# Halving the steps of an attention block, with new bank rings and orders in the other stages

### What does this kernel compute?

```python
# x: (4, 1024, 256), 16 heads of 16
qkv = x @ Wqkv.T
(pf, _), _ = jax.lax.scan(step, (params0, mom0), (Kc, Vc))   # 8 chunks: gradient steps of a small memory MLP
mem_tok = _mem_read(Q, pf)
tokens = jnp.concatenate([P, mem_tok, x], axis=1)            # 16 + 1024 + 1024 tokens
q, k, v = split(tokens @ Wqkv_attn.T)
scores = where(causal, q @ k.T / sqrt(16), -1e9)
o = softmax(scores) @ v
y = gelu(o @ Wo.T @ ffW1.T + ffb1) @ ffW2.T + ffb2
out = y[:, 16 + 1024:, :]
x = layernorm(x + out * _mem_read((out @ Wqkv.T)[..., :D], pf))
h = silu(tlin(x, w1)) * tlin(x, w2)                          # ternary weights, hidden 1024
h = gelu(tlin(h, h1)); h = gelu(tlin(h, h2))
x = layernorm(x + tlin(h, w3))
```

### What does the change do?

In attention, each block becomes: first pair of scores, two maxima, first part of the values, second pair of scores, two maxima, second part of the values. PLACES goes from 3 to 2. Where the values come in one part, the second pair of scores and its maxima follow it. In the projections, a ring over five banks replaces the padded plan; the test for inexact weights ("any") moves behind tile 2, the first turn of the maxima behind tile 6, and the first scores stand among the 12 maxima that are left, two after each pair of scores. In the mixing stage the banks are shifted, two inverses of the sums are taken elsewhere, and the last tile's r, mean and var stand among the groups of the first feed-forward layer, whose input is loaded and cut earlier; the large weights get tiles of their own and are loaded in three steps, the first of them earlier.

```diff
-PLACES = 3
+PLACES = 2
...
-                    for pair in range(GROUP // PAIR):
+
+                    def scores_and_maxima(pair):
                         after, x = divmod(b + AHEAD, BLOCKS_UNIT)
                         if not (after and last):
                             slot_free(u, SLOT_OF[("scores", x, pair)], last)
                             scores(u + after, par ^ after, x, pair)
                         maxima(b, pair)
-                    values(u, par, b, lambda: maxima(b, 2))
+
+                    scores_and_maxima(0)
+                    values(u, par, b, lambda: scores_and_maxima(1))
 
             pe.sem_inc(pv_done, NP_SLOTS // 2)
-            turn_max(None, 0)
-            for e in range(EARLY_END, MAX_START):
-                max_entry(0, 0, e)
...
             for b in range(AHEAD):
                 for pair in range(GROUP // PAIR):
                     if b:
                         pe.wait_ge(exp_done, 2 * (b - 1) + pair + 1)
...
                     scores(0, 0, b, pair)
+                    for _ in range(2):
+                        max_entry(0, 0, rest.pop(0))
+            for e in rest:
+                max_entry(0, 0, e)
...
+                if i == TURN_AFTER:
+                    ring_free(i, "turn")
+                    turn_into(first_nt_ps, 0)
                 if i == F1_AFTER:
+                    pe.wait_ge(any_ready, 1)
+                    ring_free(i, "any")
+                    nc.tensor.matmul(ps[0:1, PROJ_RING.bank(i, "any"), 0:1], ones[:, 0:1], any_inexact[:, :], start=True, stop=True).then_inc(proj_ready, 1)
...
-                first_layer(-1, 0, MEAN_AT)
-                skip(-1, FFN_MEAN, FFN_MEAN + 1)
-                first_layer(-1, MEAN_AT, KF)
+                pe.wait_ge(x1_lo, 1)
+                for m in range(KF):
+                    if m == MEAN_AT:
+                        skip(-1, FFN_MEAN, FFN_MEAN + 1)
+                    weighted(-1, f"u{m}", x1_p)
+                    if m == 0:
+                        mix_steps("r")
+                    if m == 1:
+                        mix_steps(("mean",))
+                    if m == 3:
+                        mix_steps(("var",))
+                    weighted(-1, f"w{m}", x1_p)
...
-                    if 0 < i < NT - 1 and m in (1, 5):
-                        invert_sums(i + 1, 2 + m // 4)
+                    if 0 < i < NT - 1 and m == 0:
+                        invert_sums(i + 1, 2)
...
                     mix_low(kind, i, m, [t[:, 0, :] for t in hz_p], z_full)
+                    if i + 2 < NT:
+                        invert_sums(i + 2, 3)
```

More of the change, by code:

```diff
@@ L59, with __init__ @@
 class BankPlan:
-    def __init__(self, owners, slots, banks=8, names=None):
-        self.owners, self.banks, self.names = owners, banks, names or range(banks)
+    def __init__(self, owners, slots, banks=8):
+        self.owners, self.banks = owners, banks
         assert slots % banks == 0 and len(owners) == slots
@@ L73, in bank @@
     def bank(self, slot):
-        return self.names[slot % self.banks]
+        return slot % self.banks
     def ready(self, i, slot):
@@ L102, with __init__, bank, ready @@
 PROJ = ["q0", "q1", "kx0", "kx1", "z", "vx0", "vx1", "km0", "km1", "vm0", "vm1"]
[L104 to L109, removed]
+F1_AFTER, TURN_AFTER = 2, 6
+class Ring:
+    def __init__(self, steps, reader, banks):
+        self.steps, self.banks = steps, banks
+        self.at = {x: n for n, x in enumerate(steps)}
+        self.readers = [reader(x) for x in steps]
+    def bank(self, *x):
+        return self.banks[self.at[x] % len(self.banks)]
+    def ready(self, *x):
+        return sum(r != "turn" for r in self.readers[:self.at[x] + 1])
+    def given(self, *x):
+        n = self.at[x]
+        return self.readers[n], self.readers[:n + 1].count(self.readers[n])
+    def before(self, *x):
+        n = self.at[x] - len(self.banks)
+        return self.given(*self.steps[n]) if n >= 0 else None
+def proj_order():
+    out = []
+    for i in range(NT):
+        out += [(i, name) for name in PROJ]
+        out += [(i, "any")] if i == F1_AFTER else []
+        out += [(i, "turn")] if i == TURN_AFTER else []
+    return out
+PROJ_RING = Ring(proj_order(), lambda x: x[1] if x[1] in ("any", "turn") else "act" if x[1].startswith("vx") else "dve", (0, 1, 2, 3, 7))
+EARLY_FROM, EARLY_SLOTS = F1_AFTER + 1, range(1, 9)
+PROJ_HI = [n for n in PROJ if not n.startswith("v")]
 SUB = TILE // 2
@@ L427, in build @@
         sb = sb_in(ctx)
-        x1_p, a_p = (parts(n, k) for n, k in (("x1", KD), ("a", KF)))
+        x1_p = parts("x1", KD)
+        ffw_lo_p = [sb(f"ffw_lo_p{n}", [P, KF, P], F32R) for n in range(2)]
+        a_p = parts("a", KF)
         act_u = sb("act_u", [P, 2, TILE])
@@ L500, in build @@
         nt_ps = [sc_ps[SLOT_OF[("turn", ti, None)] % 2][:, 0, :] for ti in range(HALVES)]
+        first_nt_ps = ps[:, PROJ_RING.bank(TURN_AFTER, "turn"), :]
         po_ps = ps[:, 7, :]
@@ L698, in load_v, with store_neg @@
                 sp.dma_start(v_in[:, :, :], v_units[bass.ds(u, 1)].rearrange("o p t n -> (o p) t n")).then_inc(v_loaded, 16)
+            def store_neg(u, ti, par):
+                sp.wait_ge(negT_copied, HALVES * u + ti + 2)
+                for hl in range(GROUP):
+                    first = HEAD_ROWS * (hl % 2) + CONST
+                    sp.dma_start(q_stack[par][first:first + COMB + 1:COMB, hl // 2, ti * TILE:(ti + 1) * TILE].bitcast(F32),
+                                 neg_row[2 * hl:2 * hl + 2, :].bitcast(F32)).then_inc(neg_stored[ti], 16)
             for half in range(HALVES):
@@ L801, in _, with load_rest @@
                     load_x(i + 1)
[L802 to L810, removed]
+            def load_rest(n):
+                first, last = ((AT_H1, AT_H2), (AT_H2, AT_W3), (AT_W3, AT_W1))[n]
+                sp.dma_start(ffw_rest["ghd"[n]][:, :, :].bitcast(F32), ffw_dram[0][:, :, first:last]).then_inc(rest_loaded[n], 16)
+            sp.wait_ge(mix_ready, MIX_AT[("o", NT - 1, KD - 1)] + 1)
+            load_rest(0)
             def load_x1(i):
@@ L1068, in after, with read_out, ring_free @@
                 pe.wait_ge(done[e], n)
+            def read_out(reader, n):
+                if reader == "turn":
+                    pe.wait_ge(negT_copied, n + 1)
+                else:
+                    pe.wait_ge(done[reader], n)
+            def ring_free(*x):
+                if PROJ_RING.before(*x):
+                    read_out(*PROJ_RING.before(*x))
             def max_entry(cycle, par, e):
@@ L1079, in take_max, with turn_into @@
                                  start=True, stop=True).then_inc(max_ready, 1)
+            def turn_into(dst, half):
+                pe.wait_ge(neg_ready, 2 * half + 2)
+                for qt in range(TILE // P):
+                    mm = nc.tensor.transpose(dst[0:2 * GROUP, qt * P:(qt + 1) * P], neg[:, qt, :, :].rearrange("p h c -> p (h c)"), ident[:, :])
+                mm.then_inc(negT_ready, 1)
             pe.sem_inc(negT_ready, 1)
-            pe.sem_inc(proj_ready, plan.used)
             for i in range(NT):
@@ L1088, in group @@
                     slot = PROJ.index(name)
[L1089 to L1090 removed]
+                    ring_free(i, name)
                     for at, terms in pairs:
                         for k, (w, x) in enumerate(terms):
[L1093 removed]
+                            mm = nc.tensor.matmul(ps[:, PROJ_RING.bank(i, name), at], w, x, start=k == 0, stop=k == len(terms) - 1)
                     mm.then_inc(proj_ready, 1)
@@ L1129, in _ @@
                         mm.then_inc(f1_ready, 1)
[L1132 to L1137, removed]
             def slot_free(u, i, last=False):
@@ L1151, in turn_max @@
             def turn_max(u, ti):
[L1153 to L1159, removed]
+                slot_free(u, SLOT_OF[("turn", ti, None)])
+                turn_into(nt_ps[ti], HALVES * (u + 1 - ti) + ti)
             def scores(of, par, b, pair):
@@ L1230, in unit @@
                         maxima(b, pair)
-                    values(u, par, b, lambda: maxima(b, 2))
+                    scores_and_maxima(0)
+                    values(u, par, b, lambda: scores_and_maxima(1))
             pe.sem_inc(pv_done, NP_SLOTS // 2)
-            turn_max(None, 0)
-            for e in range(EARLY_END, MAX_START):
-                max_entry(0, 0, e)
+            last_of = {PROJ_RING.bank(*x): x for x in PROJ_RING.steps[-len(PROJ_RING.banks):]}
+            rest = list(range(EARLY_END, MAX_START))
             for b in range(AHEAD):
@@ L1240, in _ @@
                         pe.wait_ge(exp_done, 2 * (b - 1) + pair + 1)
-                    elif score_ps(0, pair) is sc_ps[SLOT_OF[("turn", 0, None)] % 2]:
-                        pe.wait_ge(negT_copied, 2)
+                    else:
+                        first = PAIR * (SLOT_OF[("scores", b, pair)] % 2)
+                        for bank in range(first, first + PAIR):
+                            read_out(*PROJ_RING.given(*last_of[bank]))
```

(84 more changed lines are left out.)

166 lines of the change are left out of this document (67 added, 99 removed).

### What does the profiler show before the change?

The page is one execution under the profiler, slowest core; times in us unless marked ns, Lnnn a source line. Parts: engine busy times, 40 slices in busy tenths (PEclk is TensorE's granted clock), DMA queues, the critical chain, the costliest instruction groups (busy, mean ns, idle before and its releaser), DMA issues. The chain is left out here.

```text
span 2593.6 us, 41900 instructions
## 1 busy us (share of the span) xinstructions
PE 2458.1 (95%) x15862; PEld 1476.5 (57%) x15862; DVE 1661.2 (64%) x3236; ACT 1482.5 (57%) x1921; POOL 242.2 (9%) x332
## 2 busy tenths in 40 slices
PE   7898989999999999999999999988979999999998
PEld 4556654444444444444444443666658888888886
DVE  3555677888888888888888884677533343423432
ACT  3433337667767667667667678666644444434442
POOL 5120000110110110110110102111100000000000
PEclk9999989999999999999999999999989999999999
DMA  4557851111011111011111011211040000000000
GB/s 168 202 224 251 298 217 47 57 54 55 26 37 57 57 53 57 14 49 57 57 53 57 10 53 42 92 59 65 33 187 3 22 24 24 8 16 24 24 16 8
DMA packets 80349, 185.58 MB, mean 72 GB/s; under 512 B 11506, under 2 KB 31474, under 8 KB 73458
## 3 DMA queue, kind: packets, MB, share of 16 engines
q1 hardware_dynamic: 80180, 183.32, 20.0%
HBM read 106.72 MB, written 76.04 MB: 70 GB/s over the span
## 5 line engine op out<-in xcount | busy, mean ns | idle before, releaser
L1511 ACT ACTIVATE probs<-ps 128x1024 f32<-128x1024 f32 (+3 forms) x960 | 848.6, 938 | 335.7 <-PE ps L1173 335.4
L1783 DVE TENSOR_REDUCE cmax<-ps 128x1 f32<-128x512 f32 (+4 forms) x1408 | 734.9, 570 | 152.1 <-PE ps L1078 145.5
L1078 PE MATMUL ps<-k_stack,q_stack 64*128 64x512 f32 (+4 forms) x1920 | 553.3, 423 | 21.2 <-DVE cmax L1780 8.5
L1198 PE MATMUL ps<-probs,v_aug 128*32 128x256 f32 (+2 forms) x6656 | 542.6, 400 | 0.1
L1078 PEld LDWEIGHTS ps<-k_stack,q_stack 64*128 64x128 f32 x1920 | 266.3, 184 | 326.2 <-DVE cmax L1783 151.7
L1173 PE MATMUL ps<-q_stack,k_stack 64*128 64x512 f32 (+2 forms) x1920 | 355.4, 426 | 14.5 <-ACT neg_row L1501 8.1
L1780 DVE CUSTOM_DVE_ANT_0 masked<-ps,mask_qk 128x512 bf16<-128x512 f32 x512 | 331.9, 686 | 43.3 <-PE ps L1078 42.2
L1173 PEld LDWEIGHTS ps<-q_stack,k_stack 64*128 64x128 f32 x1920 | 168.7, 185 | 187.9 <-ACT probs L1511 83.2
L1313 PE MATMUL ps<-a_hi,ffw_rest 128*128 128x512 f32 x640 | 251.9, 394 | 0.3 <-PEq L1340 0.3
L1663 ACT ACTIVATE full<-ps,cols 128x512 f32<-128x512 f32 x128 | 88.4, 691 | 281.2 <-PE ps L1313 281.2
L1313 PE MATMUL ps<-a_lo,ffw_rest 128*128 128x512 f32 x640 | 249.1, 389 | 0.0
(11 more groups left out here) (219 smaller groups left out, 2690.7 us busy)
## 6 DMA issues: line engine op xcount, KB each, us to landing
k_stack<-k_hi SPq DMA_DIRECT2D x32, 544.0 KB
ffw_in<-ffw SPq DMA_DIRECT2D x8, 1408.0 KB, 8.8
ffw_hi<-ffw_hi_st SPq DMA_DIRECT2D x8, 1408.0 KB, 4.8
ffw_lo<-ffw_lo_st SPq DMA_DIRECT2D x8, 1408.0 KB, 5.7
k_stack<-k_lo SPq DMA_DIRECT2D x16, 544.0 KB
v_in<-v_rows SPq DMA_DIRECT2D x16, 544.0 KB, 7.0
q_stack<-q_hi SPq DMA_DIRECT2D x32, 256.0 KB
ffw_rest<-ffw_hi SPq DMA_DIRECT2D x2, 4096.0 KB, 19.0
```

Of the source, the lines that this page charges most:

```text
L1078: nc.tensor.matmul(chunk_ps[(ti, m)][:, 0:w], q_stack[par][rows, hl // 2, q0:q0 + P], k_stack[par][rows, hl // 2, first:first + w], start= ...
L1198: mm = nc.tensor.matmul(po_ps[VW * hl:VW * (hl + 1), at:upto], v_aug[par][:, k, VW * hl:VW * (hl + 1)], p_t, start=s == 0, stop=s == len(E ...
L1511: nc.scalar.activation(probs[:, n % NP_SLOTS, :, first:TILE], score_ps(b, pair)[:, :, first:TILE], ACT.Exp, scale=SCALE).then_inc(exp_done, 1)
L1783: nc.vector.tensor_reduce(dst, chunk, AX.X, ALU.max).then_inc(max_taken, 1)
```

### How fast was the old version?

| what | value |
|---|---|
| median of 3 runs | 2599.88 us (2595.97 to 2600.16) |
| profiled execution, own time | 2595.38 us |
| its span | 2593.6 us |
| TensorE matmul busy | 2458.1 us (95%) |
| VectorE busy | 1661.2 us (64%) |
| ScalarE busy | 1482.5 us (57%) |
| 500 to 1600 us (attention): exponentials | 848, of 960 in all, 60 in a unit |
| 500 to 1600 us: VectorE in lines 1783 and 1780 | 637.7 + 287.8 + 37.1 us |
| 350 to 400 us (projection into attention): TensorE | 42.52 us busy, granted clock 0.83 |
| 1850 to 1900 us (end of mixing): TensorE | 39.68 us busy, granted clock 0.86 |
| 1900 to 1950 us (into feed-forward): TensorE | 41.52 us busy, granted clock 0.90 |

### What was expected?

It took TensorE's queue order in attention to set the end: 61 us less there, about 13 us into feed-forward, about 6 us between projection and attention; 80 us off 2600 gives 2520 us, between 2485 and 2562 us.

### What happened to the run time?

The edit saved 2.3% of the run time.

The changed kernel takes 2538.61 us (median of 4 runs, 2535.25 to 2541.1), against 2599.99 us for the kernel before beside it: a ratio of 0.9767, 95% interval 0.975 to 0.9784, so 61 us less. It lies in the range that was given, and yet most of the gain is not where the prediction had put it.

The account below looks back on a forecast made before the run.

Parts of the forecast that it names:

- what a clean block costs: Attention: with scores, maxima and values in two equal halves, a block takes 2.52 us instead of 2.74 us.
- 22 blocks a unit gain 0.22 us each: Attention: blocks with values in two parts save 4.8 us a unit, counted as 3.8 us, 61 us over 16 units.
- a deduction: Attention: from 4.8 to 3.8 us a unit, for masked maxima loading VectorE and two turns waiting more for an exponential.
- The steps at the two turns: Attention: two turns a unit wait more for an exponential; no separate size, part of counting 3.8 us a unit.
- the border to feed-forward: Mixing into feed-forward: groups of the first layer stand in TensorE's idle gaps, about 13 us less.
- projection into attention: Between projection and attention: flag, turn and 12 maxima no longer stand ahead of the first exponential, about 6 us less.
- The reordered inverses bring nothing I can price: Reordered inverses: no gain was counted for them.
- The other side: Attention: VectorE overloaded, scores wait mid-block; 0.1 us more in 480 blocks, 19 us won at borders, 2629 us; slower 0.04.

### Why was the prediction right in its range and wrong in its terms?

The time of 2538.61 us lies between 2485 and 2562 us, 19 us above the 2520 us forecast. Two errors work against each other: attention gave about 51 us less than forecast, and 23 us came from stages that were priced at nothing.

**Main cause of the 61 us.** No single one: it is four parts, and the largest is two inverses taken earlier in VectorE's queue in the mixing stage, 15.8 us, shown by putting them back alone (2554.43 us). The border of mixing and feed-forward gave 14.9 us in the traces: 7 us is a gap that is nearly all a branch in TensorE's own queue, which now runs under matmuls, and 5 us is the interleaving, since with r, mean and var in order again the stretch was 37.5 us, between 32.2 and 47.1 us. The projections and their border to attention gave 6.9 and 7.9 us in the traces. Attention gave 9.7 us, of which the new block order is 5 us, since with the old order put back alone the kernel took 2543.79 us. With the feed-forward layers (0.4 us) these are the 55.8 us by which the two traces differ; the rest of the 61 us is that the traced execution of the kernel before was quicker than its median.

**Right: what a clean block costs** (one with four maxima of 512 columns). The forecast was that two equal halves take away TensorE's wait for one of the three banks of maxima: 2.52 us instead of 2.74 us. Measured 2.51 us, and the reason holds. With VectorE reading only half of each unmasked chunk the old order, too, falls from 2.74 to 2.48 us a block, and the lead of the halved order (with the one-part blocks left in the old order) shrinks from 30 us to 4 us.

**Wrong: 22 blocks a unit gain 0.22 us each.** This is the term that failed. A unit of attention has 30 blocks, 22 of them with values in two parts, and the one block read for the forecast was taken for all 22, 3.8 us a unit after a deduction. By the starts of the exponentials, only 8 of the 30 steps from block to block had that wait and became 0.23 to 0.29 us shorter. Blocks with a narrow pair of maxima had no wait before (2.24 us), and the halved order makes them 2.44 us; some seven steps a unit become 0.1 to 0.2 us longer. The steps at the two turns, where the forecast saw more waiting, gain 0.7 us each. That is not the maxima's banks, as 0.7 and 0.5 us of it stay with that lighter VectorE; in the old order the traces show scores waiting there for ScalarE's copy of the turned maxima, and in the halved order they don't. These are the steps of the kernel with one-part blocks in the old order beside those of the kernel before; its unit takes 75.9 us, 2.0 us less than the 77.9 us with the old order put back in all blocks, not 3.8 us.

**Wrong: nothing was counted for blocks with values in one part.** There the second half of a block runs into the first half of the next: four maxima close together on three banks, and scores right behind scores that need an exponential. It costs 1.5 us in each unit but the last. Between 500 and 1500 us TensorE stood 31.3 us for a bank of maxima, against 11.7 us with these blocks in the old order, which is those 1.5 us. In the last unit it costs 3.7 us (66.4 us from its first to its last exponential, 62.7 us without). 3 us of these lie at the change from its first to its second half, where no maxima are left. TensorE stands 0.98 us there for ScalarE, and the granted clock is 0.69 over the 10.3 us around it:

```profile
1567.45 1.94 PE L1260 MATMUL ps<-probs,v_aug 128*32 128x512 f32 x8 [0.98 <-ACT o_st L1620]
```

With these 8 blocks in the old order the same eight matmuls take 1.06 us and the clock stays at 1.00. That kernel took 2513.41 us, 25.2 us less. So 25 of the 30 us that halving brought in it were lost in 8 of 30 blocks.

**Mis-explained: the border to feed-forward.** The sum of 13 us was close to the 14.9 us measured, but it rested on groups of the first layer filling gaps, and that is 5 us. The gap of 7.15 us was no wait that had to be filled. For 6.06 us of it TensorE's queue was in its own branch on the flag, from 1905.1 us on, behind the last mixing step; the banks of the first layer had been opened at 1905.0 us. In the changed kernel the branch takes 3.41 us and TensorE's matmuls run meanwhile, and with r, mean and var in order again the gap stayed away too. This is read from the traces; no run moved the branch alone. The last 2.3 us are busy time at a higher granted clock (0.82 against 0.75).

**Small and right: projection into attention.** With the flag, the turn and 12 maxima no longer ahead of the first exponential, 6 us were forecast from the end of the projections to the first values, and 7.9 us measured in the traces; no run tried it alone.

**Not priced: the inverses and the ring.** "The reordered inverses bring nothing I can price" missed 16 us. The trace had TensorE waiting there for ScalarE's squares, 2.33 us in the tile read; that the squares waited for VectorE, behind a cut, behind ScalarE, behind GpSimd, behind the late inverse, is read by following the chain of one tile. With the wait went a stretch of lower clock in most tiles: TensorE's busy time in that stage fell by 6.6 us, and was back with the inverses put back. An inverse of 256 columns takes 1.75 us. The Trainium skill, "VectorE: DVE Perf Modes", section "First, the fixed hardware budget", says that VectorE computes a reciprocal by an iterated divide with a repeat count of 8; the trace agrees that it is dear, with 3.3 us for 512 columns against 0.69 us for a subtraction of that size. What the ring over five banks gives in the projections (17.1 to 12.9 us in a tile) is read from the traces alone; no run put the old banks back.

**The other side.** It was said that VectorE could be too slow for masked maxima on three banks, and scores could wait for exponentials in mid-block. The waits for exponentials did rise, from 53 to 91 us of weight loads between 500 and 1500 us, and fell back to 53.8 us with the one-part blocks in the old order; but running matmuls hid them, and no matmul is listed with such a wait. The three banks did cost, 31.3 us in that stretch, and took part of the gain and never all of it.

### What carries over to other kernels?

A saving read from one block is multiplied only by the blocks that show the same wait: measure every step of a period before multiplying, and look at the odd blocks, since an order that evens out the usual ones can clump the others. Where an engine works in order, a long instruction may be early for its own result and late for the queue behind it; follow one wait back through every engine to its first cause before calling a reordering worthless. Where a profile names no other engine for a gap, look at the engine's own queue, as a branch can be the whole of it and can be moved under running work. Cut two traces at the same places of the program before explaining a difference, as a total in range can be made of wrong terms.

### What did the runs show of the hardware?

The granted clock, in part at 1.2 and in part at 2.4 GHz, made a visible part of a short border: the same 87 matmuls were 29.74 us busy at 0.75, 27.42 us at 0.82 and 25.11 us at 0.89, in the kernel before, the one with the last mixing steps in order, and the kernel after. A branch of TensorE's queue took 6.06 us in the kernel before, with TensorE idle, and 3.41 us in the kernel after, where matmuls given out earlier ran on beneath it. A semaphore behind a reciprocal of 3.35 us in VectorE's queue was given 0.01 us after the reciprocal had begun. Two matmuls of 16 columns cost TensorE 0.31 us behind two scores, nearly the 0.32 us of two matmuls of 512 columns in the same place; behind four scores they cost 0.10 us. A table load on ScalarE took 1.28 us in the mixing stage, began less than 0.02 us after the activation ahead of it and was followed within 0.02 us by the next. The Trainium skill, "ScalarE: Activation LUTs", section "What ACT_TABLE_LOAD costs", has 1283 ns for the load, with which the trace agrees, and another 1380 ns for a drain, which this trace doesn't show; here the measurement decides.
